# Scaling the rows of a product behind the matmul instead of ahead of it, in a graph layer on one core

## The diff under test

The relu of the centered x goes to the product with W as it is. VectorE inverts std, multiplies diag by it, and multiplies the product's rows by the result on the way out of PSUM. ScalarE makes relu(h / std) tile by tile, with 1/std as the scale of the instruction, in place. GpSimd adds the two. ScalarE copies a transposed chunk one chunk earlier in its order, and its square roots stand among the scaled relus. The two par factors are multiplied by each other where diag was scaled, and diag itself is scaled later, after the second sum of squares.

```diff
 GpSimd
-                def times_diag(c):
-                    pool.wait_ge(relu_made, c + 1)
-                    by_row(c, hd_sb, diag_sb).then_inc(hd_made, 1)
-
-                def scale_e(c):
-
+                def add_e(c):
                     pool.wait_ge(e_summed, c + 1)
-                    by_row(c, e_sb, std0).then_inc(e_made, 1)
-
-                pool.wait_ge(diag_made, 2)
+                    pool.wait_ge(h_made, (c + 1) * CHUNK)
+                    rows = e_sb[:, c * CHUNK:(c + 1) * CHUNK, :]
+                    gp.tensor_tensor(rows, rows, h_sb[:, c * CHUNK:(c + 1) * CHUNK, :], ALU.add).then_inc(e_made, 1)
+
                 for c in range(CHUNKS):
-                    times_diag(c)
-                for c in range(CHUNKS):
-                    scale_e(c)
-                for c in range(CHUNKS):
-                    pool.wait_ge(h_relu, c + 1)
-                    by_row(c, h_sb, std0).then_inc(h_made, 1)
+                    add_e(c)
                 pool.wait_ge(center_made, 1)
-                pool.wait_ge(h_made, CHUNKS)
 ScalarE
-                def relu_h(c):
-                    act.wait_ge(e_summed, c + 1)
-                    rows = h_sb[:, c * CHUNK:(c + 1) * CHUNK, :].rearrange("p r d -> p (r d)")
-                    s.activation(rows, rows, ACT.Relu).then_inc(h_relu, 1)
+                def scale_h(c):
+
+                    act.wait_ge(factor_made, 2 * c + 1)
+                    for r in range(c * CHUNK, (c + 1) * CHUNK):
+                        s.activation(h_sb[:, r, :], h_sb[:, r, :], ACT.Relu, scale=std0[:, r:r + 1]).then_inc(h_made, 1)
...
                 for c in range(CHUNKS):
                     relu_x(c)
+                    if c >= 1:
+                        copy_hT(c - 1)
                     square_x(c)
                     if c == 1:
                         copy_affine()
-                    if c >= 2:
-                        copy_hT(c - 2)
+                root_x(0)
+                copy_hT(CHUNKS - 1)
                 for c in range(CHUNKS):
-                    root_x(c)
-                    if c < 2:
-                        copy_hT(CHUNKS - 2 + c)
-                for c in range(CHUNKS):
-                    relu_h(c)
+                    if c + 1 < CHUNKS:
+                        root_x(c + 1)
+                    scale_h(c)
 VectorE
-                def sum_e(c):
+                def scale_hw(c):
+
                     dve.wait_ge(std0_made, c + 1)
                     r = std0[:, c * CHUNK:(c + 1) * CHUNK]
-                    ordered(v.reciprocal(r, r))
+                    v.reciprocal(r, r).then_inc(factor_made, 1)
+                    dve.wait_ge(factor_made, 2 * c + 1)
+                    d = diag_sb[:, c * CHUNK:(c + 1) * CHUNK]
+                    v.tensor_tensor(d, d, r, ALU.mult).then_inc(factor_made, 1)
+                    dve.wait_ge(factor_made, 2 * c + 2)
                     dve.wait_ge(hw_made, c + 1)
-                    v.scalar_tensor_tensor(out=tiles(e_sb, c), in0=tiles(h_sb, c), scalar=0.0,
-                                           in1=acc[:, c, :].rearrange("p (r d) -> p r d", d=D),
-                                           op0=ALU.max, op1=ALU.add).then_inc(e_summed, 1)
+                    v.tensor_tensor(tiles(e_sb, c), acc[:, c, :].rearrange("p (r d) -> p r d", d=D), per_tile(diag_sb, c),
+                                    ALU.mult).then_inc(e_summed, 1)
...
+                def times_par():
+                    dve.wait_ge(par_spread, 1)
+                    ordered(v.tensor_copy(par_sb, acc[:, LAST, 0:4]))
+                    for j in range(2):
+                        ordered(v.tensor_tensor(par2_sb[:, j:j + 1], par_sb[:, 2 * j:2 * j + 1],
+                                                par_sb[:, 2 * j + 1:2 * j + 2], ALU.mult))
                 def scale_diag():
                     dve.wait_ge(diag_landed, 16 * 2)
-                    dve.wait_ge(par_spread, 1)
-                    ordered(v.tensor_copy(par_sb, acc[:, LAST, 0:4]))
                     for j, (lo, hi) in enumerate(((0, USER_TILES), (USER_TILES, TILES))):
-                        ordered(v.tensor_tensor(par2_sb[:, j:j + 1], par_sb[:, 2 * j:2 * j + 1],
-                                                par_sb[:, 2 * j + 1:2 * j + 2], ALU.mult))
...
                 for c in range(CHUNKS):
                     center_x(c)
                     if c == 1:
-                        scale_diag()
+                        times_par()
                 for n in range(CHUNKS + 2):
-                    for lag, step in ((0, var_x), (2, sum_e)):
+                    for lag, step in ((0, var_x), (2, scale_hw)):
                         if 0 <= n - lag < CHUNKS:
                             step(n - lag)
+                    if n == 1:
+                        scale_diag()
+                        dve.wait_ge(diag_made, 2)
 TensorE
                 def turn_h(c):
-                    pe.wait_ge(hd_made, c + 1)
+                    pe.wait_ge(relu_made, c + 1)
```

More of the change, by code:

```diff
@@ L154, in gnn_kernel @@
         relu_made = sem("relu_made")
-        h_relu = sem("h_relu")
         e_summed = sem("e_summed")
@@ L161, in gnn_kernel @@
         diag_made = sem("diag_made")
-        hd_made = sem("hd_made")
+        factor_made = sem("factor_made")
         x_plus_h = sem("x_plus_h")
```

## The computation

```
def _layernorm(x): return (x - mean(x)) / sqrt(var(x) + 1e-05)        # over the 64 columns

h = maximum(_layernorm(x), 0.0)
u = par_u[0] * par_u[1] * (diag_u[:, None] * h[:2048] @ W_u) + h[:2048]
i = par_i[0] * par_i[1] * (diag_i[:, None] * h[2048:] @ W_i) + h[2048:]
e = concatenate([u, i])
y = adj @ (adj.T @ e)
out = x + _layernorm(y) * gamma + beta + h
```

## The kernel as it stood

| | |
|---|---|
| median of 3 runs | 389.8 us (389.58 to 389.98) |
| the profiled execution's own time | 389.55 us |
| its span in the profile | 387.7 us |
| PE busy | 376.2 us (97%) |
| DVE busy | 274.8 us (71%) |
| ACT busy | 210.3 us (54%) |
| POOL busy | 154.0 us (40%) |
| granted TensorE clock | 1.0 |

### One profiled run, no edit

The page is one execution under the profiler, slowest core; times in us unless marked ns, Lnnn a source line. Parts: engine busy times, 40 slices in busy tenths (PEclk is TensorE's granted clock), DMA queues, the critical chain, the costliest instruction groups (busy, mean ns, idle before and its releaser), DMA issues.

```text
span 387.7 us, 10754 instructions
## 1 busy us (share of the span) xinstructions
PE 376.2 (97%) x4510; PEld 202.1 (52%) x4510; DVE 274.8 (71%) x267; ACT 210.3 (54%) x415; POOL 154.0 (40%) x160
## 2 busy tenths in 40 slices
PE   6899999999999999999999999999999999999984
PEld 5764555554546354554546354555545364545354
DVE  5997664998757676877667687768777576877136
ACT  4833674767654828374563829274563729283032
POOL 3894632623624615516234160606233350615013
PEclk9999999999999999999999999999999999999999
DMA  7999999999999999999899989989898989000002
GB/s 229 352 348 348 350 349 350 350 350 348 349 349 348 348 348 348 348 315 326 282 315 296 314 293 310 299 257 328 277 319 290 313 295 319 20 0 2 2 29 108
DMA packets 106071, 107.78 MB, mean 278 GB/s; under 512 B 2377, under 2 KB 104777, under 8 KB 106057
## 3 DMA queue, kind: packets, MB, share of 16 engines
q1 hardware_dynamic: 105760, 107.55, 87.1%
q10 hardware_dynamic: 296, 0.02, 0.1%
HBM read 106.25 MB, written 1.31 MB: 277 GB/s over the span
## 4 chain that ended last, share of the span: by engine, by line
PE 94%; DVE 2%; ACT 1%; DMA 1%; issue 1%; ACTq 0%; POOL 0%; POOLq 0%
PE t_ps L665 44%; PE acc L683 37%; PE acc L695 9%; DMA at<-in_L_gnn_diag_i_dram 1%; PE acc L655 1%; PE acc L744 1%; ACT tT_q L408 1%; PE t_ps L744 1%; PE acc L751 0%; DVE a_in L584 0%; DVE at L489 0%; DVE a_in L599 0%; DVE a_in L604 0%; ACT at_last L414 0%; PE t_ps L751 0%
## 5 line engine op out<-in xcount | busy, mean ns | idle before, releaser
L531 DVE STREAM_TRANSPOSE at<-a_in 128x1024 f32<-128x1024 f32 x160 | 184.3, 1209 | 44.8 <-issue 23.2
L280 POOL TENSOR_TENSOR moved<-a_in,zero_sb 32x512 f32<-32x512 f32 x114 | 117.5, 1030 | 187.0 <-DMA a_in<-in_adj_dram 179.9
L665 PE MATMUL t_ps<-a_in,e_sb 128*64 128x256 f32 x1600 | 177.0, 380 | 0.0
L665 PEld LDWEIGHTS t_ps<-a_in,e_sb 128*64 128x64 f32 x1600 | 113.2, 137 | 69.5 <-issue 14.5
L683 PE MATMUL acc<-at,t_rep 32*64 32x512 f32 x2560 | 142.7, 590 | 0.3 <-DVE t_rep L551 0.3
L396 ACT COPY moved<-a_in 32x512 f32<-32x512 f32 x190 | 116.9, 615 | 20.9 <-DMA a_in<-in_adj_dram 16.5
L683 PEld LDWEIGHTS acc<-at,t_rep 32*64 32x64 f32 x2560 | 54.6, 132 | 85.9 <-issue 85.0
L408 ACT COPY tT_q<-tT_sb 32x256 f32<-32x256 f32 x160 | 64.5, 403 | 19.6 <-DVE tT_sb L544 16.2
L401 ACT COPY tT_hi<-t_ps 64x256 f32<-64x256 f32 x20 | 7.4, 368 | 105.9 <-PE t_ps L665 105.8
L536 DVE STREAM_TRANSPOSE at_last<-moved 128x2048 f32<-128x2048 f32 x19 | 43.0, 2263 | 3.5 <-POOL moved L280 3.5
L544 DVE TENSOR_TENSOR tT_sb<-t_ps,tT_hi 64x512 f32<-64x512 f32 x20 | 13.6, 679 | 36.5 <-ACT tT_hi L401 36.5
(11 more groups left out here) (71 smaller groups left out, 91.2 us busy)
## 6 DMA issues: line engine op xcount, KB each, us to landing
a_in<-in_adj_dram SPq DMA_DIRECT2D x100, 1024.0 KB, 8.8
resid<-in_x_dram SPq DMA_DIRECT2D x5, 256.0 KB, 4.8
out_dram<-a_in SPq DMA_DIRECT2D x5, 256.0 KB, 2.0
at<-in_L_gnn_W_u_dram SPq DMA_DIRECT2D x2, 16.0 KB, 3.6
at<-in_L_gnn_W_i_dram SPq DMA_DIRECT2D x2, 16.0 KB, 3.6
at<-in_L_gnn_par_u_dram ACTq DMA_DIRECT2D x1, 0.0 KB
at<-in_L_gnn_par_i_dram ACTq DMA_DIRECT2D x1, 0.0 KB
at<-in_L_gnn_diag_u_dram ACTq DMA_DIRECT2D x1, 8.0 KB, 4.1
```

Of the source, the lines that this page charges most:

```text
L280: gp.tensor_tensor(dst, src, zero, ALU.subtract).then_inc(last_moved[b], 1)
L531: v.transpose(dst, src).then_inc(turned[b][g], TURN // 2)
L665: ins = t.matmul(t_ps[o:o + D, b, 0:W], e_sb[:, c * CHUNK + r, :], a_in[:, slot, r, :], start=(c == 0 and r < 2), stop=(c == CHUNKS - 1 an ...
```

## Timing with the edit

Change in run time: +0.82%.

| | before | changed |
|---|---|---|
| median of 6 runs | 389.77 us (389.58 to 389.98) | 392.91 us (392.45 to 393.6) |
| ratio | | 1.0082, 95% interval 1.0071 to 1.0092 |
| the profiled execution's own time | 389.55 us | 392.58 us |
| its span | 387.7 us | 390.4 us |
| DVE busy | 274.8 us | 277.0 us |

The changed kernel is 3.1 us slower. GpSimd has 10 us less to do over the span, and none of it shows.

A forecast was written before the change was run, and what follows sets the result against it. The prediction took TensorE, delayed through the first apply, to bound the kernel. From chains of 2 us (projection) and 3 us (VectorE) it took 2.7 us: 389.8 + 2.7 = 392.5 us, range 391.0 to 394.2.

The forecast's parts named there:

- two chains of 2 and 3 us: Ahead of the first apply: projection ending 2 us late through ScalarE's pieces, and VectorE's late addition of the halves giving 3 us.
- TensorE sets the end: Whole kernel: TensorE hardly waits after the first projection starts, so delay of the first apply (32.78 us) delays the end one for one.
- the W products are done 0.9 us earlier: TensorE's start: transposes begin behind the warm-up, W products done near 17.2 us, 0.9 us earlier, a gain lost on ScalarE.
- ScalarE's pieces follow each other every 0.23 us: ScalarE's 40 relu instructions of 128x64: short ones overlap, 0.23 us from one to the next, ending near 26 us with three roots.
- the last chunk of e is complete at 27.1 us: End of making e: GpSimd's addition of about 1.1 us follows ScalarE's pieces, which end near 26 us, giving 27.1 us.
- the projection then ends near 28.9 us: First projection on TensorE: one fifth of 8.78 us follows the last chunk of e, ending near 28.9 instead of 26.9 us.
- VectorE starts its transposes near 23.5 us: VectorE before the addition of the halves: last scaling awaits the fifth root (about 22.4 us), transposes start near 23.5, not 20.29 us.
- nothing becomes shorter between the addition of the halves and the apply: Before the first apply: the addition begins at 30.4 instead of 27.42 us, and its delay reaches the apply, giving 3 us.
- the transfers of adj don't give the time back: Adjacency loads: the blocks are already landed where these stages read them, so transfers don't catch up the lost time.

## Looking back

### Why the prediction was right

The prediction was 392.5 us, slower; measured were 392.91 us against 389.77 us before. The main cause of the loss: ScalarE's scaled relu in 40 pieces, with the square roots between them, lets a chunk of e be made only every 2.10 us, where TensorE takes 1.76 us to project one. Behind it stands a second holder of the same pace: VectorE's small product of diag and 1/std waits for GpSimd's additions. In the changed kernel it only makes VectorE later; once the pieces are gone, it holds a chunk to 2.10 us by itself. With the pieces alone replaced by whole chunks the kernel took 393.9 us, with the small product alone left out 392.4 us, with both taken out 389.5 us, which is the time before. The 2.7 us that the prediction added were chosen between two chains of 2 and 3 us, and not worked out; that the apply then came 2.66 us late owes something to errors that cancelled.

- That TensorE sets the end and a late first apply is paid in full: held. The apply starts 2.66 us later, and what follows it takes 354.9 us before and 355.0 us after.
- That the W products are done 0.9 us earlier and that this brings nothing: the second half held, and the first was too small. They were done at 16.6 instead of 18.2 us, 1.5 us earlier, and TensorE then waited 2.34 us for the first chunk of e.
- That ScalarE's pieces follow each other every 0.23 us: held. Eight pieces of 355 ns take 2.02 us, which is 0.238 us from one to the next ((2.02 - 0.355) / 7). The Trainium skill, ScalarE: Activation LUTs, section What ACT_TABLE_LOAD costs, gives 186 ns + 0.833 ns per column, 93 ns more for a scale that is read from a column, and an overlap of 93 ns between neighbours; from that page one estimates 332 ns for a piece and 239 ns from one to the next. The trace agrees on the distance (238 ns) and shows a single piece a little longer (355 ns).
- That the last chunk of e is complete at 27.1 us: it was, at 27.13 us, by errors that cancelled. ScalarE began its pieces at 15.5 instead of 16.1 us, but pieces and roots took 10.2 us (15.48 to 25.71 us) instead of 9.9, GpSimd started 0.14 us behind them, and its addition of two full operands took 1.28 us, not the 1.05 us of its multiplication by one number per row, which the prediction had rounded to 1.1 us.
- That the projection then ends near 28.9 us: it ended at 29.5 us. The step left out that a TensorE that waits may come back slower: behind the 2.34 us wait its granted clock was 0.50 for three microseconds. With TensorE kept busy by transposes that nobody reads, the clock stayed at 1.0 and the projection took 10.1 instead of 10.5 us, but the distance from its start to the apply stayed at 16.47 us, so in the trace the half clock cost nothing by itself. Only with one of VectorE's six transposes moved behind its addition of the halves as well did the distance fall, to 16.00 us. With that transpose moved alone the kernel took 391.89 us, 1.0 us less than the changed kernel, of which the trace explains 0.2 us; the rest is open.
- That VectorE starts its transposes near 23.5 us, because its last scaling waits for the fifth root behind ScalarE's pieces: 23.77 us. The root came at 21.9 us, earlier than the 22.4 us assumed, and the small product then took 0.97 instead of 0.17 us. The prediction had no term for VectorE waiting for GpSimd. It named one of two holders of the pace and would have forecast a gain from whole chunks, where the kernel lost 1.0 us more (393.9 against 392.9 us).
- That nothing becomes shorter between the addition of the halves and the apply: this step failed by half a microsecond. From the start of the addition to the apply it took 5.36 us before and 4.88 us after, since ScalarE, which copies two quarters of the last chunk in between, had held the chain up before (halves added by 28.10 us, the result copied on from 28.58 us) and was done in time after (31.20 and 31.24 us). VectorE's 3.1 us of delay thus became 2.66 us.
- That the transfers of adj don't give the time back: held, as the equal remainders of 354.9 and 355.0 us show.

### What to carry to other kernels

Cost an instruction by its pitch, not by its columns: 40 relus of 64 columns filled 10.0 us where 5 of 512 filled 2.8 us, and what matters is whether the pieces for one chunk, with the root between them (2.10 us), fit under the time the consumer takes for it (1.76 us). Before moving a small elementwise step to VectorE, ask what GpSimd does at that moment and whether the step has both inputs in SBUF; here 8 columns cost up to 1.24 us. When taking one cause out doesn't help, or makes it worse, look for a second one with the same pace before dropping the first: only the kernel without either showed what both cost, 3.3 us (from 3.1 us above the kernel before to 0.1 us below it).

### What the hardware showed that was not expected

VectorE's product of two 128x8 operands in SBUF took 0.17 us with GpSimd idle. When it started during one of GpSimd's additions it took 0.46 to 1.24 us, depending on how much of the addition was left: in the changed kernel it ended 0.02 us behind the addition in all three cases, at 18.93, 21.03 and 23.13 us. VectorE's other operations kept their times while GpSimd was adding: the reciprocal of 128x8 0.20 us, six transposes 6.87 us, and, in the kernel with whole chunks and no small product, the product with one operand in PSUM 0.69 us. The kernel before has the milder form of it: its centering, which also reads two operands in SBUF, took 0.69 us twice while GpSimd was idle and 1.05, 0.82 and 0.82 us beside GpSimd's work, and one of GpSimd's multiplications beside it took 1.49 instead of 1.05 us. In the changed kernel, where GpSimd was idle then, all five took 0.69 us. The Trainium skill, SBUF — State Buffer, section SBUF: two separate sides, says that an operation of VectorE with two SBUF inputs and one of GpSimd that reads SBUF take turns on a shared port, whoever starts first keeping it for its whole instruction. The trace agrees: the small product waited for the end of the addition, whatever its own size.

TensorE's clock fell to half behind a wait of 2.34 us in the trace of the changed kernel and in that of the one with the later transpose. In that of the kernel without the small product, behind a wait of the same 2.34 us, it did not:

```profile
20.00:21.00 1.00, 0.92 (x10) 0.32 (x6) 0.79 (x2) 1.00 (x6) 1.00 (x1) 1.00 1.07 346
21.00:22.00 1.00, 0.93 (x10) 0.64 (x12) 0.00 (x1) 1.00 (x5) 0.17 (x2) 1.00 1.06 343
```

The Trainium skill, TensorE: Matmul & The Clock Gate, section What's actually happening, says that the gate goes by how busy TensorE has been recently and that the moment of a change varies from run to run. Traces with and without the drop behind the same wait fit that; what decided it in these three, no run here shows.
